# Means and mean squares of four normalisations in two 64-column tiles of the array

## The diff under test

One tile `ls` takes the place of `lm` and `lq`. Its sixteen matmuls use 64 columns of the array each: the means go to partitions 0 to 63 of a bank, the mean squares to partitions 64 to 127. VectorE works on 64 partitions, and ScalarE writes mean and rstd to both halves. FILLS is shortened by one tile in each window that has a normalisation.

```diff
 FILLS = [[(2, 1, 2, 1)] * 4,
-         [(2, 2, 2, 2), (2, 2, 2, 2), (3, 2, 2, 2), (2, 2, 2, 2)],
-         [(2, 2, 2, 2), (2, 2, 2, 2), (3, 2, 2, 2), (2, 2, 2, 2)],
-         [(2, 2, 2, 2), (2, 2, 2, 2), (3, 2, 2, 2), (3, 2, 2, 2)]]
+         [(2, 2, 2, 2), (2, 2, 2, 2), (2, 2, 2, 2), (2, 2, 2, 2)],
+         [(2, 2, 2, 2), (2, 2, 2, 2), (2, 2, 2, 2), (2, 2, 2, 2)],
+         [(2, 2, 2, 2), (2, 2, 2, 2), (2, 2, 2, 2), (3, 2, 2, 2)]]
...
-        stat = [("lm", w - 1), ("lq", w - 1)]
+        stat = [("ls", w - 1)]
...
     # TensorE
-                elif kind in ("lm", "lq"):
+                elif kind == "ls":
                     n = tl[1]
                     t.wait_ge(s_rb, 8 * n + 8)
                     for c in range(8):
-                        mm = t.matmul(bank, ONESM, ln_b(n, c) if kind == "lm" else ln_q(n, c),
-                                      start=(c == 0), stop=(c == 7))
+                        for p0, row in ((0, ln_b(n, c)), (64, ln_q(n, c))):
+                            mm = t.matmul(bank[p0:p0 + 64, :], ONESM[:, p0:p0 + 64], row, start=(c == 0), stop=(c == 7),
+                                          tile_position=(0, p0), skip_group_check=True)
...
     # VectorE
+                elif kind == "ls":
+                    n = tl[1]
+                    v.wait_ge(p_dn, d + 1)
+                    if n > 0:
+                        v.wait_ge(v_nrm, 8 * n)
+                    mean, var = mean_of(n)[0:64, :], var_of(n)[0:64, :]
+                    v.tensor_copy(mean, bank[0:64, :]).then_inc(v_sq, 1)
+                    v.wait_ge(v_sq, 2 * n + 1)
+                    v.tensor_mul(var, mean, mean).then_inc(v_sq, 1)
+                    v.wait_ge(v_sq, 2 * n + 2)
+                    v.tensor_sub(var, bank[64:128, :], var).then_inc(done, 1)
...
     # ScalarE
             def rstd(n):
+                if n < 4:
+                    s.wait_ge(*evac(AT[("ls", n)]))
+                    var = var_of(n)[0:64, :]
+                    s.activation(var, var, AF.Ln, bias=cf("eps")[0:64, :]).then_inc(s_ln, 1)
+                    s.copy(mean_of(n)[64:128, :], mean_of(n)[0:64, :])
+                    s.wait_ge(s_ln, n + 1)
+                    s.activation(rstd_of(n)[0:64, :], var, AF.Exp, scale=-0.5)
+                    s.activation(rstd_of(n)[64:128, :], var, AF.Exp, scale=-0.5).then_inc(s_rs, 1)
+                    return
```

More of the change, by code:

```diff
@@ L165, in tile_order @@
     u0 = u0[24:]
-    tiles += u0[:4] + [("op", 3, oc) for oc in range(8)] + u0[4:16] + [("lm", 3), ("lq", 3)] + u0[16:]
+    tiles += u0[:4] + [("op", 3, oc) for oc in range(8)] + u0[4:16] + [("ls", 3)] + u0[16:]
     ends = [len(tiles)]
@@ L798, in dense @@
                         mm = t.matmul(bank, w2(c, oc * 128, 128), yw(w, c), start=(c == 0), stop=(c == 7))
-                elif kind in ("lm", "lq") and tl[1] >= 4:
+                elif kind in ("lm", "lq"):
                     n = tl[1]
@@ L1320, in dense_out @@
                     v.wait_ge(p_dn, d + 1)
-                    if 0 < n < 4:
-                        v.wait_ge(v_nrm, 8 * n)
                     v.tensor_copy(mean_of(n), bank).then_inc(done, 1)
@@ L1328, in dense_out @@
                     v.wait_ge(p_dn, d + 1)
-                    v.wait_ge(v_sq, n + 1)
+                    v.wait_ge(v_sq, n + 5)
                     v.tensor_sub(var_of(n), bank, var_of(n)).then_inc(done, 1)
@@ L2115, in u_stage @@
             def u_stage(tb, first, last, todo):
-                stat = AT[("lq", 3 if tb == 0 else 5)]
+                stat = AT[("ls", 3) if tb == 0 else ("lq", 5)]
                 for d in range(first, last):
@@ L2474, in _ @@
                     todo = 0
-                elif tl[0] == "lq":
+                elif tl[0] == "ls":
                     rstd(3)
```

## The program it belongs to

```python
def _layernorm(x, axis=-1, eps=1e-5):
    m = jnp.mean(x, axis=axis, keepdims=True)
    v = jnp.var(x, axis=axis, keepdims=True)
    return (x - m) / jnp.sqrt(v + eps)
...
    x = L0_attn_x
    x = _layernorm(x + _L0_attn_ref(x, ...), axis=-1)   # linear attention with a decay per head, then out_w
    x = _layernorm(x + _L0_ffn_ref(x, ...), axis=-1)    # w1/w2 with silu, h1, h2 with gelu, w3
    return x
```

## The kernel as it stood

| | |
|---|---|
| time, median of 2 runs | 2554.3 us (2457.38 to 2651.22) |
| profiled execution, own time | 2456.57 us |
| its span, slowest core (all: 2443.2 to 2455.0) | 2455.0 us |
| TensorE busy in the span | 2420.5 us, 99% |
| VectorE busy | 1758.9 us, 72% |
| ScalarE busy | 625.6 us, 25% |
| GpSimd busy | 258.3 us, 11% |
| TensorE's share of the chain that ended last | 90% |
| of it the means and mean squares (L807) | 1% |

### Profiler output for the unedited kernel

How to read it: one execution, slowest core, us unless ns; L and a number is a source line. 1 busy time by engine, 2 the same in 40 slices (tenths; PEclk the granted TensorE clock), 3 DMA queues, 4 the chain that set the end, 5 groups by cost and what they waited for, 6 DMA issues and landing times.

```text
span 2455.0 us, 39496 instructions; the slowest of 8 cores (2443.2 to 2455.0 us)
## 1 busy us (share of the span) xinstructions
PE 2420.5 (99%) x13428; PEld 1249.1 (51%) x13428; DVE 1758.9 (72%) x2342; ACT 625.6 (25%) x1063; POOL 258.3 (11%) x448
## 2 busy tenths in 40 slices
PE   8999999999999999999999999999999999999997
PEld 3444444445555545555544444455555445555446
DVE  3566566777787766778766798767787657878675
ACT  4343434521211211111111355311111111211113
POOL 2000002200100101000010122100100101101010
PEclk9999999999999999999999999999999999999999
DMA  9554556836656575565576688455645655465662
GB/s 151 96 104 56 101 134 94 114 65 102 103 96 112 92 157 101 91 118 92 99 155 112 115 133 128 81 92 98 113 90 107 143 106 108 86 116 101 128 137 91
DMA packets 131877, 265.10 MB, mean 108 GB/s; under 512 B 9442, under 2 KB 80482, under 8 KB 131044
## 3 DMA queue, kind: packets, MB, share of 16 engines
q0 software_dynamic: 88768, 205.55, 52.7%
q1 hardware_dynamic: 42916, 57.02, 7.3%
HBM read 440.79 MB, written 27.26 MB: 191 GB/s over the span
## 4 chain that ended last, share of the span: by engine, by line
PE 90%; DMA 4%; DVE 2%; issue 1%; ACT 1%; POOL 1%; DVEq 0%; ACTq 0%; SPq 0%; POOLq 0%
PE PS L1106 34%; PE PS L994 18%; PE PS L943 12%; PE PS L1085 6%; PE PS L1041 6%; PE PS L781 3%; PE PS L817 3%; PE PS L798 2%; PE PS L1155 2%; DMA PB<-wc 1%; DMA R<-x1d 1%; PE PS L1219 1%; DMA R<-spd 1%; PE PS L807 1%; PE PS L789 1%
## 5 line engine op out<-in xcount | busy, mean ns | idle before, releaser
L1106 PE MATMUL PS<-R,PB 128*128 128x512 bf16 x2784 | 626.3, 379 | 0.0
L1106 PEld LDWEIGHTS PS<-R,PB 128*128 128x128 bf16 x2784 | 272.3, 98 | 296.0
L994 PE MATMUL PS<-R,PB 128*128 128x512 bf16 x1600 | 349.7, 379 | 1.0 <-DVE TMPA L1547 1.0
L994 PEld LDWEIGHTS PS<-R,PB 128*128 128x128 bf16 x1600 | 156.6, 98 | 189.3 <-issue 1.5
L2223 ACT ACTIVATE R<-TMPA,CFS 128x512 bf16<-128x512 f32 x123 | 85.9, 717 | 257.9 <-DVE TMPA L1713 131.9
L1379 DVE TENSOR_TENSOR PB<-PB 128x2048 bf16<-128x2048 bf16 x41 | 50.1, 1222 | 89.0 <-DMA PB<-h2p 40.9
L1106 PE MATMUL PS<-R 128*128 128x512 bf16 x480 | 108.5, 379 | 0.0
L1106 PE MATMUL PS<-X1T,PB 128*128 128x512 bf16 x480 | 107.5, 379 | 0.0
L701 POOL DMA_DIRECT2D PB<-h2p x96 | 51.0, 535 | 533.7 <-PE PS L1085 318.1
L701 POOL DMA_DIRECT2D PB<-h1p x92 | 48.8, 533 | 516.0 <-PE PS L1085 305.7
L692 POOL DMA_DIRECT2D PB<-w x100 | 70.2, 703 | 245.8 <-PE PS L943 193.6
(11 more groups left out here) (337 smaller groups left out, 3896.4 us busy)
## 6 DMA issues: line engine op xcount, KB each, us to landing
PB<-h2p POOLq DMA_DIRECT2D x96, 512.0 KB, 8.0
PB<-h1p POOLq DMA_DIRECT2D x92, 512.0 KB, 8.0
PB<-w POOLq DMA_DIRECT2D x100, 256.0 KB, 5.9
R<-h1p POOLq DMA_DIRECT2D x36, 512.0 KB, 8.7
R<-h2p POOLq DMA_DIRECT2D x32, 512.0 KB, 9.4
spd<-R SPq DMA_DIRECT2D x54, 256.0 KB, 10.5
R<-spd SPq DMA_DIRECT2D x7, 1792.0 KB, 13.6
PB<-w3p POOLq DMA_DIRECT2D x24, 512.0 KB, 11.7
```

Source lines behind the costliest of these rows:

```text
L994: mm = t.matmul(bank, unit(u, c * 128, 128), opnd(kind, tb, o, c), start=(c == 0 and k < 3), stop=(c == 15), skip_group_check=True)
L1106: mm = t.matmul(bank, unit(u, c * 128, 128), opnd(kind, tb, o, c), start=(c == 0 and role[0] == "S"), stop=(c == 15), skip_group_check=True)
```

## Forecast, written ahead of the run

The prediction took TensorE to bound the kernel where the change acts: 6.9 us saved in four normalisations, less 0.4 us for stalls, leaves 6.5 us, so 2456.6 - 6.5 = 2450.1 us, with a range of 2441 to 2461 us.

## Measured

Run time stayed within half a per cent, up by 0.24%.

The changed kernel takes 2461.84 us (median), 1.0024 of the kernel before with a 95% interval of 1.0013 to 1.0035: on some 2456 us that is 5.9 us more (3.2 to 8.6), where 6.5 us less had been forecast. Ratios, and spans averaged over cores, leave out the executions in which a whole die ran slower at a lowered clock. In the profiled execution of the changed kernel (2484.45 us) cores 2 and 3 ran their first 190 us at a lowered clock; so what follows is read from core 7, which has a span of 2443.2 us before (clock 0.999) and 2447.3 us after (clock 0.998).

The account below looks back on a forecast made before the run.

Parts of the forecast that it names:

- TensorE bounds the kernel around the normalisations: Around the first normalisation TensorE is busy 77.04 of 79.00 us, so columns taken from it should come off the end.
- Pairs of half-width matmuls run together: In the statistics of each normalisation, sixteen matmuls take 1.72 us instead of 3.45; four normalisations save 6.9 us.
- Copy and square no longer overlap matmuls, and the bank stays taken for 2.1 us, which should just clear: After the statistics, VectorE holds the bank about 2.1 us; its next user comes two tiles later, at 1.72 us a tile.
- ScalarE's 1.3 us per normalisation mostly hide: ScalarE's added copy and second exponential, 2 x 0.63 us per normalisation, should mostly hide because ScalarE is busy only 32.88 us.
- 0.4 us in all for stalls: Allowance for small stalls over the whole kernel, taken off the 6.9 us saving.
- The way to the other side: Pairs run serially, saving nothing; later bank release and longer ScalarE chain stall TensorE about 1 us per normalisation: 2461 us.
- The fourth normalisation: Counted like the other three in the saving of 4 x 1.73 = 6.9 us.

## Review

### Why the prediction was wrong

The prediction forecast 2450.1 us, 6.5 us less than before; 2461.84 us were measured, 0.24% more (0.13% to 0.35%).

**Main cause.** In the scan the change lengthens the path from the statistics to rstd, and VectorE, which waits for rstd in the middle of its queue and is fully busy behind it, passes the delay to TensorE. In the first normalisation, from the first statistics matmul to the product of mean and rstd (the join) it was 156.86 - 150.74 = 6.12 us before and 157.93 - 150.79 = 7.14 us after. Two things made up this 1.0 us. ScalarE's copy and second Exp added 1.25 us. The matmuls ended 1.6 us earlier, but only 0.2 us of that reached the join, because VectorE's copy and square, which had run beside the second eight matmuls, now stood behind the last one. From the join to TensorE's next product that waits for VectorE (the first output products of the window's last chunk) it took 15.4 us before and 15.5 us after: a fixed load of VectorE, on which TensorE's 1.6 us had no influence. The same sum holds where parts of the change were made alone:

| kernel | first statistics matmul to join, us | to TensorE's next wait of this kind, us | ratio to before |
|---|---|---|---|
| before | 6.12 | 21.51 | |
| the change | 7.14 | 22.65 | 1.0024 |
| the change without ScalarE's copy and second Exp (half of mean and rstd not made) | 5.93 | 21.45 | 1.0000 |
| before, with ScalarE's copy and second Exp alone | 7.31 | 22.79 | 1.0021 |
| the change, join moved behind two evictions | 7.33 | 19.88 | 0.9984 |
| before, join moved likewise | 8.79 | 21.27 | 0.9986 |

The rows are one core each. The other cores whose clock was full lie within 0.1 us in the second number, but in the fifth row six of them have 19.71 or 19.72 us. In the first four rows the second number is the first plus 15.4 to 15.5 us. The added ScalarE work alone, put into the kernel before, costs as much (0.21%, interval 0.09% to 0.33%) as the whole change.

Point by point:

- **TensorE bounds the kernel around the normalisations (busy 77.04 of 79.00 us), so columns taken from it come off the end.** This step failed. The average hid a stretch in which VectorE was busy 15.10 of 15.10 us and TensorE waited 1.05 and 0.60 us for it at the end. A wait of TensorE at the end of such a stretch says that VectorE sets its length; shorter matmuls only lengthen that wait.
- **Pairs of half-width matmuls run together, saving 1.73 us per normalisation.** Right but for a little: 1.60 us (1.85 instead of 3.45 us).
- **Copy and square no longer overlap matmuls, and the bank stays taken for 2.1 us, which should just clear.** The length was about right (2.26 us from the start of the copy to the end of the subtraction), but the question was the wrong one. Not the bank of the statistics stalled TensorE, but that of the V tile behind it (1.81 us), because its eviction stood behind the product that waits for rstd. With that product moved behind the evictions and all banks as they were, the wait was gone and the kernel took 0.9984 of before.
- **ScalarE's 1.3 us per normalisation mostly hide, as it is busy only 32.88 of 79 us; 0.4 us in all for stalls.** This is the term that was mis-sized: it measured 1.25 us each, passed on in full. Taking it out of the changed kernel gave 1.0000 in place of 1.0024; adding it to the kernel before cost 1.28 us per stretch.
- **The way to the other side: pairs run one after the other, and TensorE stalls by 1 us each, 2461 us.** The time came out so, but its first half did not happen; the stalls were about 2 us each, and a saving of 1.6 us stood against them. That its 2461 us lies near the measured time is luck.
- **The fourth normalisation** was counted like the other three, but it lies among the feed-forward products and its delay takes another way: VectorE waits there for ScalarE's half of an eviction, which stands behind rstd, 6.12 us instead of 4.92. TensorE then waited 2.05 us for VectorE, where it had not waited before; with ScalarE's copy and second Exp left out (and the join moved in the scan) 0.85 us were left.

The Trainium skill, "TensorEngine Tiling (Array Packing)", section "PSUM Bottleneck", says that tiling speeds up TensorE and not what empties PSUM, which may then bind. The traces agree: VectorE's copy and subtraction, which read the statistics from PSUM, take 0.68 to 0.69 us on 64 partitions as on 128.

**What stays open.** The waits and the one halved clock on core 7 explain 3.9 us; the measured difference is 5.9 us with an interval of 3.2 to 8.6. Much of the rest goes with the clock. Averaged over the eight cores, the median execution of the changed kernel (of 35) has a span of 2453.6 us at a mean granted clock of 0.9970, and that of the kernel before (24 executions) 2448.4 us at 0.9978. As TensorE is busy for 99% of the span, 0.0008 of the clock over 2450 us is by my estimate worth 2.0 us; with the 2.5 us of longer waits less saved matmuls that makes 4.5 of the 5.2 us. Where the clock fell differs from core to core: behind the fourth normalisation on four of the eight cores in the profiled execution, after a wait of 2.05 us that all eight had. Why it fell on these and not on the others is not shown.

### What to carry to other kernels

Before taking work off the engine that is busiest on average, look at the waits it still has in that stretch: if they end a run in which another engine is busy without a gap, that engine is the bound there. An operation that waits for a long chain should stand in an in-order queue behind all that does not need it; here moving one product took the changed kernel from 1.0024 to 0.9984 of the kernel before. Work on half of the partitions is not half the work: splitting a result over two halves and joining it again costs a full operation for each part.

### What the runs showed of the hardware

- VectorE and ScalarE operations of 512 fp32 columns take as long on 64 partitions as on 128: 0.68 against 0.69 us (copy), 0.63 against 0.63 us (Exp). Copying 64 partitions of the mean to the other 64 on ScalarE took 0.62 us.
- The same wait of TensorE can be followed by a halved clock (1.2 GHz) on one core and by the full one on another, in one execution. After a wait of 2.50 to 2.52 us between two dense tiles eight matmuls of 512 columns took 3.15 us on core 7 and 1.72 to 1.73 us on the other seven; after the waits of 1.81 us on core 7 the clock stayed full. After one of 2.05 to 2.06 us they took 3.05 to 3.37 us on four cores and 1.72 to 1.73 us on four. In the kernel before, behind two waits of about 1.05 and 0.60 us less than 1 us apart, the granted clock was 0.50 for some 3 us on cores 0, 2 and 5 and full on the other five. Each of these falls cost 1.3 to 1.7 us beyond the wait.
- Two matmuls of 64 array columns each, with different moving rows and the two halves of one PSUM bank as outputs, ran beside each other: sixteen of 512 columns took 1.85 us, in place of 3.45 us at full width.
